# Attention scores: score products with 128 contraction rows, 116 of them zero, in place of 12

## The diff under test

`scoreT`, `head_rows` and `head_ones` get 128 partitions in place of 12. Rows 12 to 127 of `head_ones` come out zero, and VectorE clears all of `scoreT` (128 x 12,800 bf16) at the start of its part of the stage; ScalarE waits for that before its first copy. The four score products of each pair then contract over 128 rows, 116 of which are zero on both sides. Their number and their columns stay as they were.

```diff
-        scoreT = sb("scoreT", [PIECES * HEADS, BATCHES * BATCH, P], BF16)
+        scoreT = sb("scoreT", [P, BATCHES * BATCH, P], BF16)
...
-        head_rows = sb("head_rows", [PIECES * HEADS, HEADS, P])
-        head_ones = sb("head_ones", [PIECES * HEADS, HEADS, P], BF16)
+        head_rows = sb("head_rows", [P, HEADS, P])
+        head_ones = sb("head_ones", [P, HEADS, P], BF16)
...
+        blank = sem("blank")
...
             def copy(b):
+                if b == 0:
+                    act.wait_ge(blank, 1)
                 act.wait_ge(scoreT_tp.sem, scoreT_tp.after(b))
-                nc.scalar.activation(scoreT[:, b * BATCH:(b + 1) * BATCH, :], scoreT_ps[0:PIECES * HEADS], ACT.Copy).then_inc(scoreT_done.sem, 1)
+                nc.scalar.activation(scoreT[0:PIECES * HEADS, b * BATCH:(b + 1) * BATCH, :], scoreT_ps[0:PIECES * HEADS], ACT.Copy).then_inc(scoreT_done.sem, 1)
...
             dve.wait_ge(tables_in, LOADS)
+            v.memset(scoreT[:], 0.0).then_inc(blank, 1)
             chain.link(v.tensor_copy(tile_f[:], tile_b[:]))
```

## What the kernel has to compute

```python
msg = xl[src] + xr[dst]                       # 12,500 edges, 4 heads x 64
act = jnp.where(msg > 0, msg, NEG_SLOPE * msg)
e = jnp.einsum('ehd,hd->eh', act, att)
m = jax.ops.segment_max(e, dst, num_segments=n)
p = jnp.exp(e - m[dst])
...
```

## The kernel as it stood

| what | value |
|---|---|
| time, median of 3 | 3603.28 us (3601.64 to 3609.62) |
| time of the profiled execution | 3602.55 us |
| its span | 3600.4 us |
| share of the span busy: TensorE, VectorE, ScalarE, GpSimd | 82%, 59%, 49%, 40% |
| mean granted TensorE clock (1 is 2.4 GHz) | 0.906 |
| 600 to 820 us, batches and quads together: TensorE, VectorE, GpSimd busy | 88.57, 155.63, 147.97 us |
| the same stretch: granted clock | 0.50 |

### Profiler output for the unedited kernel

One profiled execution on the slowest core, in us unless ns is written; L12 is line 12 of the kernel. 1 busy time (PEld: TensorE's weight loads), 2 busy tenths in 40 slices (PEclk: granted clock), 3 DMA queues, 4 the chain that ended last, 5 costly groups with the idle time before them and its releaser, 6 DMA issues. The chain is left out here.

```text
span 3600.4 us, 58435 instructions
## 1 busy us (share of the span) xinstructions
PE 2969.6 (82%) x17260; PEld 2422.6 (67%) x17260; DVE 2133.5 (59%) x3865; ACT 1750.6 (49%) x3559; POOL 1450.7 (40%) x1529
## 2 busy tenths in 40 slices
PE   0899973337665699999999977977987895999998
PEld 0799971113344699999999955755655574888887
DVE  7566656776461566555555522752672475777777
ACT  0565640001132344444444434754664573777777
POOL 0677417660073222222222255357237432333333
PEclk9999995555587899999999999999999997999999
DMA  0555544331354233333333233343343343333433
GB/s 12 158 153 158 155 132 124 111 106 43 112 156 147 94 123 121 122 119 119 117 120 117 97 100 96 124 133 106 103 139 111 97 142 121 149 150 149 152 150 138
DMA packets 245996, 438.66 MB, mean 122 GB/s; under 512 B 36572, under 2 KB 165382, under 8 KB 245846
## 3 DMA queue, kind: packets, MB, share of 16 engines
q1 hardware_dynamic: 158966, 288.02, 24.4%
q0 software_dynamic: 29920, 64.64, 6.6%
q10 hardware_dynamic: 56960, 84.07, 6.4%
HBM read 279.34 MB, written 157.06 MB: 121 GB/s over the span
## 5 line engine op out<-in xcount | busy, mean ns | idle before, releaser
L1214 POOL TENSOR_TENSOR mid_x_buf<-mid_x_buf,mid_bd_b 128x256 f32<-128x256 f32 x320 | 238.3, 778 | 654.1 <-ACT mid_xn L1341 654.1
L1976 POOL TENSOR_TENSOR post_x1o<-post_x1b,post_bb_b 128x1024 f32<-128x1024 f32 x80 | 192.4, 2405 | 379.3 <-DMA post_x1b<-x1b_rows 379.3
L1579 PE MATMUL sum_bank<-sum_h_src,sum_sel_l 128*128 x1056 | 266.1, 397 | 92.0 <-SPq L1548 56.5
L1559 POOL DMA_INDIRECT sum_h_src<-h_rows,packed x294 | 281.8, 958 | 89.4 <-issue 85.9
L1796 POOL TENSOR_TENSOR layer_z<-layer_z,weights_nb_b 128x256 f32<-128x256 f32 x240 | 171.8, 749 | 339.5 <-DVE layer_z L1840 339.5
L1579 PEld LDWEIGHTS sum_bank<-sum_h_src,sum_sel_l 128*128 128x128 f32 x1056 | 193.4, 193 | 166.0 <-issue 144.1
L1608 DVE TENSOR_TENSOR sum_sel_l<-iota_row,pointers 128x512 f32<-128x512 f32 x132 | 91.0, 693 | 286.2 <-PE sum_bank L1579 275.1
L1470 DVE TENSOR_TENSOR mid_hidT_lo<-mid_hid,mid_hidT_hi 128x256 fp32r<-128x256 f32 x160 | 89.2, 557 | 246.1 <-ACT mid_hidT_hi L1356 246.1
L1706 PE MATMUL layer_a_ps<-layer_zT,weights_wa 128*128 128x512 f32 x480 | 217.7, 597 | 1.3 <-DVE layer_aT_lo L1810 1.3
L577 DVE TENSOR_TENSOR pre_xT_lo<-pre_xT_ps,pre_xT_hi 128x1024 fp32r<-128x1024 f32 x80 | 98.0, 1224 | 163.4 <-ACT pre_xT_hi L512 163.4
L1159 PE MATMUL mid_w_ps<-mid_xnT_hi,mid_w_hi 128*128 128x256 f32 x1280 | 182.7, 285 | 1.3 <-DVE mid_xnT_lo L1434 0.9
(11 more groups left out here) (275 smaller groups left out, 7980.1 us busy)
## 6 DMA issues: line engine op xcount, KB each, us to landing
x1b_rows<-mid_x_buf ACTq DMA_DIRECT2D x80, 512.0 KB, 3.4
post_x1b<-x1b_rows SPq DMA_DIRECT2D x80, 512.0 KB, 3.5
pre_x_buf<-in_x_dram SPq DMA_DIRECT2D x79, 512.0 KB, 3.8
mid_x_buf<-in_x_dram SPq DMA_DIRECT2D x79, 512.0 KB, 4.3
out_dram<-post_x1o SPq DMA_DIRECT2D x78, 512.0 KB, 2.6
layer_h_row<-h_rows SPq DMA_DIRECT2D x60, 512.0 KB, 4.3
h_rows<-rows SPq DMA_DIRECT2D x60, 512.0 KB, 3.2
scores_prow<-pair_pointers SPq DMA_DIRECT2D x44, 256.0 KB, 3.4
```

The lines of the kernel that those rows point to most:

```text
L1214: ins = nc.gpsimd.tensor_tensor(x_buf[:, s, n:n + HID], x_buf[:, s, n:n + HID], bd2_b[:, n:n + HID], ALU.add)
L1559: pool.indirect_dma_start(out=h_src[:, i, :], out_offset=None, in_=h_dram, in_offset=bass.IndirectOffsetOnAxis(ap=env.packed[:, i, 0:1], a ...
L1579: nc.tensor.matmul(bank[:, bass.ds(tile & (BANKS - 1), 1), 0:HID], sel[:, k // QUAD % R, u, :], h_src[:, bass.ds(item, 1), :], start=False ...
L1976: nc.gpsimd.tensor_tensor(x1o[:, r, :], x1b[:, u % RB, :], bb_b[:], ALU.add).then_inc(x1o_done.sem, 1)
```

## On the chip

Change in run time: -1.3%.

The changed kernel takes 3559.05 us (median of 4, 3555.33 to 3562.78) against 3604.18 us; the ratio is 0.9874, 95% interval 0.9863 to 0.9886. The forecast was 3574 us with a range of 3550 to 3600. The profiled execution has a span of 3559.0 us, and the mean granted clock went from 0.906 to 0.925.

A forecast was written before the change was run, and what follows sets the result against it. The prediction took TensorE at 1.2 GHz to bound the last 20 quads, VectorE once the clock rose. Its terms, -27 us there, -6 us while batches run and +4 us for the memset, summed to -29 us: 3574 us, range 3550 to 3600.

The forecast's parts named there:

- The memset: VectorE at the stage's start: clearing 12,800 elements takes 10.6 us, less if bf16 goes faster; some 6 us idle there; +4 us.
- The price of TensorE's work: Last 20 quads: TensorE busy 89.84 us with 422 products, 1.06 us a pair, 4.26 us a quad at 1.2 GHz.
- The time in which batches run: 5 us bursts of products, 7 us without: clock may rise late in some bursts, GpSimd is near; -6 us.
- The lone quads: Last 20 quads: clock rises to 2.4 GHz, VectorE sets the pace, 56 us in place of 85; -27 us.
- the 2 us for the rise: Last 20 quads: some 2 us of the saving lost until the clock rises.
- Zeros on full rows count as activity: Score products on 128 rows, mostly zeros, lift TensorE's clock to 2.4 GHz, as the next stage's opening zero products suggested.
- The prediction's rival: Whole stage: clock doesn't rise, only the memset is left, 3609 us; a slower result was given 0.07.
- half of that steady work already has 128 rows, and yet the clock never rises: Last 20 quads before the change, clock 0.50: observation ahead of expecting 128-row score products to lift it; no size of its own.

## Review

### Why the prediction was right in its direction and wrong in its cause

**The main cause.** The larger part of the 45 us has nothing to do with the clock. TensorE went over between mask products of 128 rows and score products of 12 rows twice a pair, and each time it lost 0.107 us, because the new weights were not loaded while the products before them ran. Such a loss is called a gap here. With every product of a pair on 12 rows (a kernel that leaves out the masks of the node rows from 12 on) the gaps went too, at a clock of 0.50, and the kernel took 3570.6 us instead of 3604.2: 34 us. Halving the number of changes by order alone, with the same products, took 22 us off (3582.8 us). The clock is the smaller part. In the lone quads, the last 20, which run when the batches are through, the kernel without gaps takes 70.5 us at 0.50 and the changed one 55.6 us, with the clock at 1.00 from 840 us on: 15 us. The memset gives 6.5 us back.

**The price of TensorE's work was misread.** The prediction said that the change adds no column, and let nothing but the clock help. It costed TensorE at 1.06 us a pair and took that as the price of 1,024 columns at 1.2 GHz. It isn't: 1,024 / 1.2 GHz is 0.853 us, the changed kernel took 0.85 us at the same clock, and the 0.21 us left over were the two gaps. The rows that it used held that: 89.84 us for 422 products, of which four in five have 128 columns and one has 512, are 84.4 pairs, and 84.4 times 0.853 is only 72 us. The timeline before showed each load starting with its product and not ahead of it. This is the step that failed, and the sum was short by it: -29 us forecast, -45 us measured. That 3559 us still lies within 3550 to 3600 is owed to a wide range, and to the lone quads, where VectorE's pace sets the end and hides what made TensorE faster; that part is luck.

**The time in which batches run was mis-sized for the same reason.** Forecast -6 us, by a clock that rises late in some bursts of products; measured -19.0 us (297.3 to 278.3). The clock did rise in some of these bursts, to 0.57 on average from 600 to 820 us, but in part when the products had run out, as from 608 to 612 us. VectorE waits there for the filled buffers of each quad, so each gap taken away counts: 0.8 us a batch. The 12-row kernel without gaps, at 0.50 throughout, has 279.0 us there, so the clock added less than 1 us.

**The lone quads.** Forecast 56 us and 2 for the rise of the clock, against 85: -27 us; measured 87.2 to 55.6, -31.6 us. The end state was forecast well: VectorE at 2.45 to 3 us a quad, TensorE waiting for it. But of the 31.6 us 16.7 (87.2 to 70.5) came from the gaps and 14.9 from the clock. No row gave the 2 us for the rise: it came some 5 us after the first lone quad began.

**"Zeros on full rows count as activity".** The trace of the kernel before bears this out for the products that open the next stage: zeros on both sides, 128 rows, from 945.92 us, after 11.42 us without a product. The clock was 0.50 from 946 to 950 us and 1.00 from 953 to 956 us (columns: stretch, busy us of TensorE, its weight loads, VectorE, ScalarE and GpSimd, granted clock, DMA share, GB/s).

```profile
948.00:950.00 2.00, 2.00 (x4) 0.81 (x3) 0.49 (x1) 0.00 (x0) 0.66 (x2) 0.50 0.67 217
950.00:953.00 3.00, 3.00 (x6) 1.24 (x5) 0.60 (x2) 0.00 (x0) 0.83 (x3) 0.71 0.87 315
```

In the changed kernel it rose at 840 us, some 5 us after the unbroken work began, with 116 of 128 rows zero in the score products. But there the gaps had gone as well, so this kernel alone doesn't show which of the two lifted it.

The prediction's rival, that the clock doesn't rise and only the memset is left, at 3609 us, did come about in two other kernels. With score products of 64 rows the time was 3611.4 us, and with 128 rows but one head of four on 12 rows it was 3613.1 us; both have two gaps a pair. Averaged over its columns the second has 114 rows, more than the 112 of a kernel with 96-row score products, which has no gap and took 3559.4 us with the clock at 1.00. With 12 rows in all products of a pair and no gap the clock stayed at 0.50 as well. So the clock rose only in the kernels whose quads have no product of fewer than 96 rows; these are also without gaps. Whether gaps hold the clock down, or only the few-row products that bring them, is not shown: no run has gaps without few-row products. Idle time as such didn't bring the clock down: from 840 to 882 us TensorE was idle 9.7 of 42 us at 1.00. The prediction knew only the rows. It took "half of that steady work already has 128 rows, and yet the clock never rises" as a sign that more rows were wanted, where the same kernel also had gaps.

The Trainium skill, in "TensorE: Matmul & The Clock Gate", section "What's actually happening", says that "the default state is throttled, and activity releases the throttle". The changed kernel agrees with it; the 12-row kernel without gaps, busy 19.55 of 20 us at 0.50, shows that being busy isn't all.

**The memset.** Forecast +4 us, measured +6.5 us. At the rate of the small one, 640 elements in 0.59 us, it would have taken 11.8 us and not 10.6 as the prediction has it; it took 5.39 us, and the trace shows it as 6,400 elements of uint32, half of 12,800. VectorE had the time free for that: behind the memset it still waited 3.41 us for the gathers. What the prediction missed is GpSimd: the first gather took 7.49 us beside the memset, and 1.01 us once ScalarE did the clearing; that kernel took 3551.1 us. That +4 came near +6.5 is luck, since the way was another. With its own +4 us the rival would have stood at 3607 us, not 3609.

The Trainium skill, in "GPSIMD Engine Reference", section "1. Specifications", has GpSimd's SBUF interfaces shared with VectorE, with contention beside VectorE instructions in a 2-port perf mode or with two SBUF inputs. The stretched gather agrees with the sharing; a memset has no input, and no run here tells in which mode this one ran or whether the interface is what held the gather.

### What to carry to other kernels

Compare the distance of TensorE's starts with columns over the clock before calling it bound by work: 1.07 us for 1,024 columns at 1.2 GHz were a fifth loss. Where short products with few rows go by turns with full ones, group them by rows (22 us here) or pad the few to 96 or 128 rows (45 us). A clock that stayed down under unbroken work went here with products of few rows. Clear padding on an engine that idles, here ScalarE, and not on one that works beside the gathers which start the stage: that was worth 8 us.

### What the runs showed of the hardware that was not expected

- A change between 128 and 12 or 64 rows costs 0.107 us at 1.2 GHz; between 128 and 96 rows nothing, and between products that all have 12 rows nothing either.
- The Trainium skill, in "TensorE: Matmul & The Clock Gate", section "The mechanism", lists that weight loads overlap products in flight only where their row groups differ, and names the background weight buffer as a second way before that list. Here the loads ran ahead where the rows were alike (128 and 128, 96 and 128, 12 and 12) and waited where they differed more (12 or 64 against 128), so for this kernel the "only" of the list doesn't hold; the measurement decides.
- A small share of few-row products goes with a low clock: with 128 of 1,024 columns on 12 rows it was 0.50 for the whole stage. Whether by their rows or by the gaps that they bring isn't separated.
- A VectorE memset of 5.39 us stretched a gather of GpSimd from 1.01 to 7.49 us.
- No run shows what makes the weights wait at such a change of rows.
